# Four-layer graph network: edge passes without loops on four engines

### Which function is being tuned?

```python
# layer 0 (mlp), 32 edge features
x = jnp.concatenate([node_feats[src], node_feats[dst], edge_feats], axis=1)
m = jnp.maximum(x @ W1 + b1, 0.0) @ W2 + b2
return jax.ops.segment_sum(m, dst, num_segments=N_NODES)
# layer 1 (gatv2), 16 edge features, 4 heads
g = jax.nn.leaky_relu(xl[src] + xr[dst] + e, NEG_SLOPE)
logits = jnp.einsum('ehc,hc->eh', g, att)
amax = jax.ops.segment_max(logits, dst, num_segments=n)
ex = jnp.exp(logits - amax[dst])
denom = jax.ops.segment_sum(ex, dst, num_segments=n)
alpha = ex / (denom[dst] + 1e-16)
out = jax.ops.segment_sum(xl[src] * alpha[..., None], dst, num_segments=n)
```

### What was edited?

`over_batches` no longer makes a loop: every batch of both passes is a step with a Python integer for its number, on TensorE, VectorE, ScalarE and SyncE alike. So every semaphore target and offset in these streams is a constant.

```diff
-def over_batches(first, step, eng, start):
-
-    loops = (NB - start) // U - 1
-    for n in range(first, start):
-        step(Batch(0, n))
-    with eng.Fori(0, loops) as it:
-        for c in range(U):
-            step(Batch(it, start + c))
-    for n in range(start + loops * U, NB + 3):
+def over_batches(first, step):
+
+    for n in range(first, NB + 3):
         step(Batch(0, n))
...
-            over_batches(-3 if soft else -2, step, sp, start)
+            over_batches(-3 if soft else -2, step)
...
-            over_batches(-2 if soft else -1, step, dve, start)
+            over_batches(-2 if soft else -1, step)
...
-            over_batches(-2, step, act, start)
+            over_batches(-2, step)
...
-            over_batches(-1, step, pe, start)
+            over_batches(-1, step)
```

### Where does the old version spend its time?

The page is one execution under the profiler, slowest core; times in us unless marked ns, Lnnn a source line. Parts: engine busy times, 40 slices in busy tenths (PEclk is TensorE's granted clock), DMA queues, the critical chain, the costliest instruction groups (busy, mean ns, idle before and its releaser), DMA issues. The chain is left out here.

```text
span 6118.0 us, 113657 instructions
## 1 busy us (share of the span) xinstructions
PE 4660.5 (76%) x32824; PEld 3456.1 (56%) x32824; DVE 4168.4 (68%) x8160; ACT 2147.0 (35%) x4791; POOL 4374.6 (72%) x4451
## 2 busy tenths in 40 slices
PE   5687777777777658888788888887437777777499
PEld 4566766666666646776666776775321221111199
DVE  4223766666665247777777777775579999999555
ACT  1112333333331122222222222221118888888611
POOL 5776777777777757777777777777728888888434
PEclk8556877777776555555656555555558888999799
DMA  6855766666666535555555555555322232222297
GB/s 171 161 153 133 209 181 185 180 180 184 177 184 161 130 84 149 147 150 150 150 148 151 148 150 155 153 149 135 82 85 89 89 95 89 91 93 62 64 369 294
DMA packets 1006989, 903.98 MB, mean 148 GB/s; under 512 B 645039, under 2 KB 932839, under 8 KB 990116
## 3 DMA queue, kind: packets, MB, share of 16 engines
q1 hardware_dynamic: 678148, 707.68, 38.0%
q0 software_dynamic: 115488, 115.45, 9.1%
q10 hardware_dynamic: 212608, 72.31, 5.0%
HBM read 656.23 MB, written 239.54 MB: 146 GB/s over the span
## 5 line engine op out<-in xcount | busy, mean ns | idle before, releaser
L499 POOL DMA_INDIRECT gatv_G<-gatv_src,src_cols x1612 | 1532.2, 951 | 589.2 <-issue 446.8
L499 POOL DMA_INDIRECT mlp_G<-mlp_src,src_cols x1612 | 1535.1, 952 | 552.4 <-issue 485.9
L2205 PE MATMUL gsoft_acc<-keys,masks 128*65 128x512 f32 (+1 forms) x1568 | 847.4, 655 | 282.4 <-POOL keys L2160 278.1
L2160 POOL TENSOR_TENSOR keys<-src_lo,gsoft_ring 128x512 f32<-128x512 f32 (+1 forms) x784 | 874.1, 1129 | 143.8 <-ACT src_lo L2261 110.3
L2205 PEld LDWEIGHTS gsoft_acc<-keys,masks 128*65 128x65 f32 x1568 | 191.0, 149 | 904.0 <-POOL keys L2160 765.7
L545 DVE TENSOR_TENSOR mlp_zs<-mlp_z,mlp_G 128x448 f32<-128x448 f32 x231 | 143.9, 623 | 810.0 <-DMA mlp_G<-mlp_src,src_cols 626.4
L901 PE MATMUL gatv_sums<-gatv_msg,gatv_same 128*128 128x68 f32 x3234 | 681.9, 399 | 0.0
L901 PEld LDWEIGHTS gatv_sums<-gatv_msg,gatv_same 128*128 128x128 f32 x3234 | 678.0, 317 | 0.1
L861 PE MATMUL mlp_z<-attr_w,mlp_attrT 128*128 128x256 f32 (+1 forms) x924 | 423.2, 553 | 278.8 <-DVE mlp_hot L518 193.2
L2257 ACT ACTIVATE src_lo<-src_lo,gsoft_flat 128x512 f32<-128x512 f32 (+1 forms) x784 | 547.0, 698 | 155.6 <-DVE src_lo L2343 155.6
L2343 DVE SCALAR_TENSOR_TENSOR src_lo<-gsoft_above,gsoft_steep,work 128x512 f32<-128x512 f32 (+1 forms) x784 | 570.1, 728 | 35.1 <-ACT src_lo L2261 27.5
(11 more groups left out here) (473 smaller groups left out, 8087.0 us busy)
## 6 DMA issues: line engine op xcount, KB each, us to landing
mean_block<-blocks SPq DMA_DIRECT2D x62, 1568.0 KB, 9.1
gsoft_ring<-blocks SPq DMA_DIRECT2D x105, 896.0 KB, 4.9
sums_gatv<-gatv_out_rows SPq DMA_DIRECT2D x231, 252.0 KB
mlp_rel<-rel_rows SPq DMA_DIRECT2D x231, 224.0 KB
sums_mlp<-mlp_out_rows SPq DMA_DIRECT2D x231, 224.0 KB
gatv_rel<-rel_rows SPq DMA_DIRECT2D x231, 224.0 KB
blocks<-masks SPq DMA_DIRECT2D x31, 1568.0 KB
blocks<-work SPq DMA_DIRECT2D x31, 1568.0 KB, 6.6
```

Of the source, the lines that this page charges most:

```text
L499: pool.indirect_dma_start(out=G[:, b.gq, j * L.gathered:(j + 1) * L.gathered], out_offset=None, in_=L.gather_table, in_offset=bass.Indirec ...
L2160: nc.gpsimd.tensor_tensor(by_half(heavy[:, n % W_SLOTS, 0:w], j), by_half(weight[:, n % E_SLOTS, 0:w], j), counts_of(m, u), ALU.mult).then ...
L2205: pe.matmul(acc[j % 2][0:W, 0:width(j)], H[:, h, 0:W], heavy[:, n % W_SLOTS, 0:width(j)], start=h == 0, stop=h == KN - 1).then_inc(added, 1)
```

### How fast was the old version?

| | |
|---|---|
| median of 3 runs | 6116.33 us (6116.02 to 6117.25) |
| profiled execution, its own time | 6119.98 us |
| its span in the profile | 6118.0 us, 113657 instructions |
| busy: TensorE, VectorE, ScalarE, GpSimd | 76%, 68%, 35%, 72% |
| gathers of the first pass, first and last start | 80.4 and 2132.7 us |
| gathers of the second pass, first and last start | 2260.0 and 4349.6 us |
| instruction queues | 298 packets, 4.88 MB and 447 packets, 3.66 MB |

### What was expected?

The prediction took GpSimd, its program untouched, to set the pace where the change acts. With 0 from the first pass and 5 to 10 us from the second, 6116 - 8 = 6108 us, range 6072 to 6128.

### Did it help?

Change in run time: +0.15%.

| | before | changed |
|---|---|---|
| median us, 29 runs each | 6117.99 (6108.38 to 6128.25) | 6128.30 (6106.22 to 6141.22) |
| ratio, 95% interval | | 1.0015 (1.0008 to 1.0022) |
| profiled execution, its own time; span | 6119.98; 6118.0 us | 6109.52; 6107.7 us |
| instructions in the trace | 113657 | 104914 |
| instruction queues | 4.88 + 3.66 MB | 4.41 + 2.30 MB |

The change costs 10 us, 0.15%. The first profiled execution of the changed kernel is no typical one: it lies 19 us under that kernel's median, at a granted clock of 0.694, the highest of all its executions (their median is 0.674). So I also read a second trace of the same kernel, taken beside the last experiments (own time 6135.16 us, clock 0.672, median there 6134.94). Where a trace of the changed kernel is not named further, it is this second one.

A forecast was written before the change was run, and what follows sets the result against it.

The forecast's parts named there:

- The first pass gives 0: First pass: GpSimd waits 32.2 us for TensorE, so at most about 30 us could be won; 0 was forecast.
- A batch costs 9.1 us through TensorE's work, not through registers: Second pass, at the loop's edge: gathers 9.10 us apart in written-out code, 9.11 inside the loop, at clock 0.50.
- Eleven loop turns of the second pass give 5 to 10 us: Second pass: eleven loop turns removed from the path, about 1 us each, to save 5 to 10 us.
- The strongest way to slower is late instructions on TensorE, 6170 us: Second pass: DMA-loaded written-out streams stall TensorE, 0.3 us more for each of 176 batches; slower by over 0.2%: 0.18.

The follow-up runs named there:

- the last comparison: The changed kernel, unchanged, timed again beside the kernel before on one chip, with every execution's granted clock: ratio 1.0022 (1.0012 to 1.0032).

### Why was the prediction wrong?

It forecast 6108 us, 8 us less; the kernel got 10 us longer, 1.0015 (1.0008 to 1.0022). The time lay 0.3 us above the upper end of the range, and on the other side. The largest of its chances, 0.44 for a change within 0.2%, covers what was measured; the forecast behind it had the sign wrong.

**The main cause.** In the second pass SyncE stores 1568 KB of the one-hot table once in eight batches. Without loop registers it issues that store 0.4 us earlier in its batch: 1.16 us behind the start of `z`, TensorE's first product of the batch, and not 1.55. That puts it 0.46 us ahead of the last of the batch's seven gathers and not 0.05 us. The gather's rows are then added 7.0 us after its issue and not 6.1 to 6.5, and at the granted clock of 0.50 the store batch takes 10.1 to 10.3 us where it took 9.3 to 9.6. What isolates it: SyncE alone written out costs 0.35% (0.23 to 0.47) with the other engines still in loops; in the fully written-out kernel the store alone, moved 0.5 us later, brings the ratio back to 1.0002 (0.9993 to 1.0010); and with the store cut to 32 KB in its early place the store batch takes 9.15 us.

**Why a few tenths count.** In the kernel before, eight batches with a store whose last gather landed 5.4 to 6.1 us after its issue (when VectorE adds its rows) took 9.1 us like any other. Landings of 6.66, 6.83 and 6.98 us gave 9.68, 9.85 and 10.02 us. So about 6.1 us were free, and what came later was paid in full. The kernel before stood at that edge.

**"The first pass gives 0."** Right. First to last gather takes 2052.3 us before, 2049.0 and 2052.8 us after. There GpSimd may be six batches ahead; that a late landing is absorbed by this is likely, but not shown.

**"A batch costs 9.1 us through TensorE's work, not through registers."** Right for an ordinary batch: its median at the low clock is 9.10 us in every kernel, looped or written out. It was taken for all batches, and this is the step that failed. The evidence for it was two pairs of gathers 9.10 and 9.11 us apart, one in the straight code ahead of the loop of the kernel before, one inside the loop. They are not alike: the pair in straight code spans an ordinary batch, the one in the loop a store batch, with its store issued late and its rows landing in 5.94 us:

```profile
2507.59 1.83 PE L861 MATMUL gatv_z<-attr_w,gatv_attrT 112*128 112x448 f32 x2 [0.23 <-DVE gatv_msg L589]
...
2509.17 0.36 SPq L411 DMA_DIRECT2D blocks<-work  x1
2509.22 0.94 POOL L499 DMA_INDIRECT gatv_G<-gatv_src,src_cols  x1 [0.30 <-issue]
...
2515.16 0.63 DVE L545 TENSOR_TENSOR gatv_z<-gatv_z,gatv_G 128x448 f32<-128x448 f32 x1 [2.00 <-DMA gatv_G<-gatv_src,src_cols]
```

The store batch in straight code is the next one: its store was issued 1.18 us behind `z`, and the gathers behind it started at 2437.02 and 2447.04 us, 10.0 us apart. The sign of the change stood in the trace of before, and I used that stretch as evidence that nothing would change.

**"Eleven loop turns of the second pass give 5 to 10 us."** Wrong in its reading. I took the longer waits of GpSimd, up to 2.6 us, for loop turns of 16 batches. Each wait of over 1 us for TensorE comes in the batch behind a store, and they stayed in the written-out kernel (up to 3.2 us). No gain from loop turns can be seen: an ordinary low-clock batch stays at 9.10 us, and 1600 us of the second pass at an equal clock of 0.54 held 1231 gathers before and 1224 after.

**"The strongest way to slower is late instructions on TensorE, 6170 us."** The wrong rival. The instruction queues carried less, 6.71 MB for 8.54 MB, as they would if the loops had brought their bodies in again at every turn. And with the second pass's stores cut to 32 KB the written-out kernel runs ordinary batches and store batches alike in 9.1 to 9.2 us at the low clock.

**What stays open.** How the 10 us add up is not shown. The 13 stores of a typical trace that lie within 0.7 us of the last gather at the low clock, with 0.5 to 0.95 us each, give 6 to 12 us. But all 24 store batches together took 245.8 and 250.3 us in two traces of the kernel before, 265.4 and 253.6 in two of the changed kernel, and still 254.3 with the store moved later, whose median time is nonetheless that of before. The dearest stores, 11.4 to 11.7 us a batch, are those issued 0.7 to 3 us ahead of the last gather. They occur in both kernels; what makes them more or fewer, and what the clock has to do with it, was not tried. Nor does the landing follow the store's lead alone: with SyncE back in its loop and the rest written out the store stood where it did before, yet the landing was 6.84 us and the store batch took 9.89 us, at a time of 1.0006 (0.9997 to 1.0015); with the store moved later the landing was 6.77 us. So the other engines' streams may have a part, which was not isolated. And 6 of the last comparison's 14.5 us go with a lower granted clock, as cause or as consequence.

### What carries over to other kernels?

Taking instructions off an engine that issues DMAs can cost time: here its next large transfer started 0.4 us earlier, and the small one behind it landed later. When code is sped up off the path, look at the batches in which a big DMA is issued, not at the ordinary ones, and try that DMA well behind the last small transfer that something waits for: here 0.7 us behind it was free, 0.02 us was not. And when a kernel has both a straight and a looped part, compare all kinds of batch in them before taking one as proof for the other.

### What did the runs show of the hardware?

- A gather issued 0.46 us behind a 1568 KB store was in the median added 7.0 us after its issue, with a 32 KB store in the same place 3.86 us after it, and where the large store fell 0.7 to 1.1 us behind the gather (two cases) 3.85 to 3.87 us after it. With the store 0.02 us behind the gather it was still 6.8 us. Where the issue of the store itself took 1.39 and 1.61 us and not 0.42, the gather 0.46 us behind its start came in 5.20 and 3.87 us.
- The Trainium skill, "DMA: Bandwidth & Descriptors", section "Queues, rings and completion order", has each DMA engine take turns between its queues, a packet at a time. By that a gather of GpSimd's queue need not wait for the whole of SyncE's store, and its lateness would be a share of it. The traces show 3.1 us more for a gather 0.46 us behind the store and do not tell how the packets lay.
- Loop registers have a price on SyncE: from the store of the sums to the store of the half it took 0.62 to 0.66 us in the loop and 0.38 us written out.
- Writing out 20 loop turns on four engines made less traffic for instructions: 6.71 MB and not 8.54 MB.
- The time of the changed kernel went with the mean granted clock (917 and 972 us per unit), that of the kernel before by 127 to 260, not clear of zero. Why they differ was not tried.
